# Layer norm's variance summed by TensorE over full squares, and root and reciprocal taken on 512 columns

## What was changed

The sum of the four tiles of squares moves from GpSimd to TensorE, as four accumulating products with the matrix of 1/512, which leave the variance on all partitions. ScalarE takes the root of 128x512 from PSUM into SBUF with eps as bias, VectorE takes its reciprocal in place, and the normalisation reads that from SBUF. The diagonal, its product, and the small steps on 128x4 are gone. PE's wait for the bank is now on the root instead of the normalisation.

```diff
-        diag = [acc[:, 0, :], acc[:, 1, :], rs[:, 0, :], rs[:, 1, :]]
+        std = [acc[:, 0, :], acc[:, 1, :], rs[:, 0, :], rs[:, 1, :]]
...
-            def sum_squares(b, ahead, t):
-
-                pool.wait_ge(sq_ready, b * NT + (ahead * NT + t + 1))
-                q = sq[t % 2]
-                nc.gpsimd.tensor_tensor(q[:, 0:2, :], q[:, 0:2, :], q[:, 2:4, :], ALU.add).then_inc(sq_half, 1)
-                pool.wait_ge(sq_half, b * NT + (ahead * NT + t + 1))
-                nc.gpsimd.tensor_tensor(q[:, 0, :], q[:, 0, :], q[:, 1, :], ALU.add).then_inc(sq_sum, 1)
...
             def layer_std(b, ahead, t):
-                r = rstd[:, 4 * t:4 * t + 4]
-                act.wait_ge(veps_ready, b * NT + (ahead * NT + t + 1))
-                nc.scalar.activation(r, r, ACT.Sqrt, scale=1.0 / C ** 2).then_inc(std_ready, 1)
+                act.wait_ge(var_ready, b * NT + (ahead * NT + t + 1))
+                nc.scalar.activation(std[t], ps[:, BANK_VAR[t % 2], :], ACT.Sqrt, bias=eps[:, :]).then_inc(std_ready, 1)
...
-            def layer_scale(b, ahead, t):
-
-                r = rstd[:, 4 * t:4 * t + 4]
-                dve.wait_ge(var_ready, b * NT + (ahead * NT + t + 1))
-                nc.vector.tensor_scalar(r, ps[:, BANK_VAR[t % 2], 0:4], EPS, None, ALU.add).then_inc(veps_ready, 1)
+            def layer_norm(b, ahead, t):
+
                 dve.wait_ge(std_ready, b * NT + (ahead * NT + t + 1))
-                nc.vector.reciprocal(r, r).then_inc(inv_ready, 1)
+                nc.vector.reciprocal(std[t], std[t]).then_inc(inv_ready, 1)
                 dve.wait_ge(inv_ready, b * NT + (ahead * NT + t + 1))
-                nc.vector.tensor_tensor(diag[t].rearrange("p (i c) -> p i c", c=P),
-                                        ident[:, :].rearrange("p (o c) -> p o c", o=1).to_broadcast([P, 4, P]),
-                                        r.rearrange("p (i o) -> p i o", o=1).to_broadcast([P, 4, P]),
-                                        ALU.mult).then_inc(diag_ready, 1)
-
-            def layer_norm(b, ahead, t):
-
-                dve.wait_ge(spread_ready, b * NT + (ahead * NT + t + 1))
                 for k in range(NK):
                     w = gb[:, k, t * W:(t + 1) * W]
-                    norm = nc.vector.scalar_tensor_tensor(out=w, in0=w, scalar=par[:, 0, k:k + 1], in1=ps[:, BANK_VAR[t % 2], :],
+                    norm = nc.vector.scalar_tensor_tensor(out=w, in0=w, scalar=par[:, 0, k:k + 1], in1=std[t],
                                                           op0=ALU.mult, op1=ALU.mult)
                 norm.then_inc(norm_ready, 1)
...
             def variance(b, ahead, t):
 
-                pe.wait_ge(sq_sum, b * NT + (ahead * NT + t + 1))
+                pe.wait_ge(sq_ready, b * NT + (ahead * NT + t + 1))
                 if t > 1:
-                    pe.wait_ge(norm_ready, b * NT + (ahead * NT + t - 1))
-                for j in range(4):
-                    last = nc.tensor.matmul(ps[:, BANK_VAR[t % 2], j:j + 1], sq[t % 2][:, 0, j * P:(j + 1) * P], avg_c[:, 0:1],
-                                            start=True, stop=True)
+                    pe.wait_ge(std_ready, b * NT + (ahead * NT + t - 1))
+                for k in range(NK):
+                    last = nc.tensor.matmul(ps[:, BANK_VAR[t % 2], :], avg_c[:, :], sq[t % 2][:, k, :], start=(k == 0),
+                                            stop=(k == NK - 1))
                 last.then_inc(var_ready, 1)
-
-            def spread(b, ahead, t):
-
-                pe.wait_ge(diag_ready, b * NT + (ahead * NT + t + 1))
-                nc.tensor.matmul(ps[:, BANK_VAR[t % 2], :], avg_c[:, :], diag[t], start=True, stop=True).then_inc(spread_ready, 1)
```

More of the change, by code:

```diff
@@ L207, in program @@
         gs = sb("gs", [P, NK])
-        rstd = sb("rstd", [P, KB])
+        eps = sb("eps", [P, 1])
         bn2 = sb("bn2", [P, KB, 6])
@@ L226, in program @@
         bias_ready = sem("bias_ready")
-        sq_half, sq_sum = sem("sq_half"), sem("sq_sum")
         x_in = [sem(f"x_in{k}") for k in range(NK)]
@@ L232, in program @@
         g_ready, mean_ready, dev_ready, sq_ready = sem("g_ready"), sem("mean_ready"), sem("dev_ready"), sem("sq_ready")
-        var_ready, veps_ready, std_ready, inv_ready = sem("var_ready"), sem("veps_ready"), sem("std_ready"), sem("inv_ready")
-        diag_ready, spread_ready = sem("diag_ready"), sem("spread_ready")
+        var_ready, std_ready, inv_ready = sem("var_ready"), sem("std_ready"), sem("inv_ready")
         norm_ready, xh_ready, xl_ready = sem("norm_ready"), sem("xh_ready"), sem("xl_ready")
@@ L435, in _ @@
         def _(pool):
-            for tile, value in ((ident, 0.0), (zero, 0.0), (ones, 1.0), (avg_c, 1.0 / C), (avg_g, 1.0 / GROUP)):
+            for tile, value in ((ident, 0.0), (zero, 0.0), (eps, EPS), (ones, 1.0), (avg_c, 1.0 / C), (avg_g, 1.0 / GROUP)):
                 nc.gpsimd.memset(tile[:, :], value).then_inc(const_set, 1)
-            pool.wait_ge(const_set, 5)
+            pool.wait_ge(const_set, 6)
             nc.gpsimd.affine_select(out=ident[:, :], in_=ident[:, :], compare_op=ALU.not_equal, fill=1.0, base=0,
@@ L444, in _ @@
                                     pattern=[[-GROUP, P // GROUP], [0, GROUP]], channel_multiplier=1).then_inc(const_set, 1)
-            pool.wait_ge(const_set, 6)
+            pool.wait_ge(const_set, 7)
             nc.gpsimd.affine_select(out=groups, in_=groups, compare_op=ALU.is_ge, fill=0.0, base=GROUP - 1,
@@ L477, in _ @@
                 nc.gpsimd.tensor_tensor(w_all[:, k, :], w_all[:, k, :], w_all_h[:, k, :], ALU.subtract).then_inc(w_lo, 1)
-            for t in range(3):
-                sum_squares(0, 0, t)
             def batch(b, final=False):
                 add_x(b, 0)
-                sum_squares(b, 0, 3)
                 for t in range(1, NT):
@@ L502, in batch @@
                     unit(slot, u)
-                if not final:
-                    for t in range(3):
-                        sum_squares(b, 1, t)
             with pool.Fori(0, BATCH - 1) as b:
@@ L626, in _ @@
             act.wait_ge(par_in, 80)
+            act.wait_ge(const_ready, 1)
             for k in range(NK):
@@ L906, in _ @@
             deviations(0, 0, 1)
-            layer_scale(0, 0, 0)
             deviations(0, 0, 2)
             layer_norm(0, 0, 0)
-            layer_scale(0, 0, 1)
             deviations(0, 0, 3)
@@ L914, in batch @@
             def batch(b, final=False):
-                layer_scale(b, 0, 2)
                 layer_norm(b, 0, 2)
-                layer_scale(b, 0, 3)
                 xn_lo(b, 0)
@@ L1002, in batch @@
                     residual(b, 3, 2)
-                    layer_scale(b, 1, 0)
                     deviations(b, 1, 2)
@@ L1006, in batch @@
                     layer_norm(b, 1, 0)
-                    layer_scale(b, 1, 1)
                     deviations(b, 1, 3)
@@ L1247, in _ @@
             mean(0, 0, 2)
-            spread(0, 0, 0)
             variance(0, 0, 1)
             mean(0, 0, 3)
-            spread(0, 0, 1)
             def batch(b, final=False):
                 variance(b, 0, 2)
-                spread(b, 0, 2)
                 variance(b, 0, 3)
-                spread(b, 0, 3)
                 pe.wait_ge(wq_in, b * (96 * HEADS) + 96)
@@ L1314, in batch @@
                     project_out(b, 3, 3)
-                    spread(b, 1, 0)
                     variance(b, 1, 1)
                     mean(b, 1, 3)
-                    spread(b, 1, 1)
             with pe.Fori(0, BATCH - 1) as b:
```

## The computation

```python
def _layernorm(x, gamma, beta):
    mu = jnp.mean(x, axis=-1, keepdims=True)
    var = jnp.var(x, axis=-1, keepdims=True)
    return (x - mu) * jax.lax.rsqrt(var + EPS) * gamma + beta
...
xn = _layernorm(xp, gamma1, beta1)          # xp: channels last
qkv = xn @ w_qkv + b_qkv                    # 8 heads
...                                         # softmax attention over 2048 positions
o = _layernorm(o, gamma2, beta2) @ w_out + b_out + xn
...
x = x + block(_gn(x))
```

## Baseline

| | |
|---|---|
| median of 3 runs | 3780.72 us |
| the profiled execution's own time | 3783.05 us |
| its span | 3781.2 us, 60021 instructions |
| busy: PE, VectorE, ScalarE, GpSimd | 3527.8, 3245.9, 2586.0, 2815.8 us |
| chain that ended last: PE, VectorE, issue, GpSimd, ScalarE | 63%, 12%, 12%, 7%, 2% of the span |
| VectorE, normalisation of blocks (L887), stretch 2800 to 2910 us | 16 instructions, mean 741 ns |
| VectorE, remainders (L895), the same stretch | 16 instructions, mean 1279 ns |
| VectorE, add of 128x4 (L821), whole span | 4 instructions, mean 162 ns |
| granted TensorE clock at 40 to 80, 80 to 120, 960 to 1000 us | 0.85, 0.73, 1.00 of full speed |

### Its profile

How to read it: one execution, slowest core, us unless ns; L and a number is a source line. 1 busy time by engine, 2 the same in 40 slices (tenths; PEclk the granted TensorE clock), 3 DMA queues, 4 the chain that set the end, 5 groups by cost and what they waited for, 6 DMA issues and landing times.

```text
span 3781.2 us, 60021 instructions
## 1 busy us (share of the span) xinstructions
PE 3527.8 (93%) x15968; PEld 2783.9 (74%) x15968; DVE 3245.9 (86%) x4413; ACT 2586.0 (68%) x3802; POOL 2815.8 (74%) x1228
## 2 busy tenths in 40 slices
PE   3999999998799999999879999999987999999997
PEld 1778888876578788887657878788765788888766
DVE  5888888898788888889878898988988888898995
ACT  2577777776367777777636777777753777777784
POOL 5588888886368888889446788888835788888892
PEclk8999999998899999999989999999998999999999
DMA  5322222223322222222332222222223222222222
GB/s 212 74 49 55 48 51 50 48 51 111 122 64 51 55 49 51 50 51 49 121 120 54 49 55 48 57 51 50 73 101 108 52 51 57 49 57 48 48 81 80
DMA packets 336237, 255.59 MB, mean 68 GB/s; under 512 B 227600, under 2 KB 252176, under 8 KB 332816
## 3 DMA queue, kind: packets, MB, share of 16 engines
q1 hardware_dynamic: 335888, 251.55, 26.4%
HBM read 86.02 MB, written 56.62 MB: 38 GB/s over the span
## 4 chain that ended last, share of the span: by engine, by line
PE 63%; DVE 12%; issue 12%; POOL 7%; ACT 2%; DMA 2%; SPq 0%; DVEq 0%; POOLq 0%; ACTq 0%
PE ps L1024 12%; PE ps L1043 9%; PE ps L1082 9%; PE ps L1083 8%; PE ps L1101 8%; PE ps L1102 8%; POOL pl L458 6%; DVE nm L711 3%; PE ps L1052 2%; DVE ps L728 2%; PE ps L1053 1%; PE ps L1219 1%; PE ps L1198 1%; PE ps L1200 1%; PE ps L1199 1%
## 5 line engine op out<-in xcount | busy, mean ns | idle before, releaser
L458 POOL TENSOR_TENSOR pl<-probs,ph 128x1024 fp32r<-128x1024 f32 x1024 | 2450.2, 2404 | 574.9 <-ACT ph L573 570.2
L711 DVE TENSOR_REDUCE nm<-ps 128x1 f32<-128x1024 f32 x1024 | 1246.9, 1219 | 253.1 <-PE ps L1043 250.1
L569 ACT ACTIVATE probs<-ps 128x512 f32<-128x512 f32 x2048 | 1108.7, 593 | 461.2 <-PE ps L1102 432.5
L573 ACT ACTIVATE ph<-probs 128x1024 fp32r<-128x1024 f32 x1024 | 1086.5, 1061 | 286.1 <-PE ps L1083 275.6
L1082 PE MATMUL ps<-ph,v_hl 128*128 128x512 f32 x2048 | 820.0, 400 | 36.3 <-POOL pl L458 20.9
L1101 PE MATMUL ps<-q_hh,k_hl 128*128 128x512 f32 x2048 | 808.6, 395 | 11.9 <-ACT probs L569 7.7
L1102 PE MATMUL ps<-q_lm,k_h 128*128 128x512 f32 x2048 | 805.1, 393 | 0.0
L1083 PE MATMUL ps<-pl,v_hl 128*128 128x512 f32 x2048 | 804.1, 393 | 0.0
L1043 PE MATMUL ps<-k_hl,q_hh 128*128 128x512 f32 x2048 | 666.7, 407 | 21.6 <-DVE nm L711 15.3
L732 DVE TENSOR_TENSOR ps<-ps,probs 128x512 f32<-128x512 f32 x896 | 626.8, 700 | 48.8 <-DVE ps L728 1.6
L728 DVE TENSOR_TENSOR ps<-ps,probs 128x512 f32<-128x512 f32 x896 | 620.2, 692 | 5.1 <-issue 2.2
(11 more groups left out here) (106 smaller groups left out, 3008.5 us busy)
## 6 DMA issues: line engine op xcount, KB each, us to landing
q_hh<-rs SPq DMA_DIRECT2D x224, 128.0 KB, 2.4
k_hl<-rs SPq DMA_DIRECT2D x224, 128.0 KB, 2.4
xb<-in_x_dram SPq DMA_DIRECT2D x16, 1024.0 KB, 8.3
w_halves<-w_scratch SPq DMA_DIRECT2D x128, 128.0 KB, 2.7
z_scratch<-xb SPq DMA_DIRECT2D x16, 1024.0 KB, 4.6
vt<-z_scratch SPq DMA_DIRECT2D x64, 256.0 KB, 3.1
out_dram<-vt SPq DMA_DIRECT2D x64, 256.0 KB, 3.1
ot_low<-ot SPq DMA_DIRECT2D x124, 128.0 KB, 2.2
```

What stands on the lines that cost most here:

```text
L458: nc.gpsimd.tensor_tensor(pl[:, u % 2, :], probs[:, u % 2, :], ph[:, u % 2, :], ALU.subtract).then_inc(pl_ready, 1)
L569: e = nc.scalar.activation(probs[:, u % 2, i * W:(i + 1) * W], ps[:, BANK_S[(2 * u + i + 64 * s) % 3], :], ACT.Exp, scale=SCALE).then_inc( ...
L573: nc.scalar.activation(ph[:, u % 2, :], probs[:, u % 2, :], ACT.Copy).then_inc(ph_ready, 1)
L711: nc.vector.tensor_reduce(nm4[:, q % 2, i, kc // 2:kc // 2 + 1], scores, op=ALU.max, axis=AX.X, negate=True).then_inc(mx_free, 1)
```

## On the chip

The edit cost 0.87% of the run time.

The changed kernel is slower: 3814.62 us (median of 4 runs, 3811.11 to 3815.19) against 3780.99 us (4 runs), ratio 1.0087, 95% interval 1.0075 to 1.0099, which is 33.6 us. Measured again with more rounds it took 3811.04 us (5 runs) against 3782.89 us (9 runs), ratio 1.0079, interval 1.0065 to 1.0093, 28.2 us. The profiled execution took 3811.11 us, its span is 3809.0 us, 27.8 us longer than before.

The account below looks back on a forecast made before the run. TensorE up to the end of the means, then VectorE, was taken to bound each batch boundary; three later batches at 9 us and an even first gave +27 us, trimmed to +24: 3805 us, 8 chances in 10 for 3785 to 3830.

Parts of the forecast that it names:

- GpSimd's two adds of squares: At batch boundaries: GpSimd's squares are no longer late, so removing its two adds buys a few microseconds, only before the first batch.
- The boundary between two batches: At each batch boundary: TensorE sets the time up to the end of the means, then VectorE, whose last remainders release the projections.
- The fourth mean comes 4.4 us later: TensorE, ahead of the fourth mean: two longer variances less one spread delay it and its deviations, 2 x 2.7 - 0.9 us.
- The reciprocal costs an estimated 3 us: VectorE, new reciprocal of 512 columns: 4 ns more per column than an add, 3 us; 0.6 us if like an add.
- The third normalisation: VectorE, third block: reading two SBUF operands beside GpSimd's add of x, its normalisation waits up to 4 us.
- About 9 us for each later batch: Later batches: last remainders end about 9 us later; 5 with a reciprocal of 0.6 us, 13 with one of 4.3 us.
- About even in the first batch: First batch: the earlier variance gives back some 4 us, so it ends about even, counted as 0 in the sum.
- Trimmed from 27 to 24 us for slack: Whole kernel: the sum 3 x 9 - 0 = +27 us, trimmed a little for slack to +24 us, 3805 us.
- The other side: Whole kernel: cheap reciprocal, early GpSimd adds, shorter chain, 9 less 2.4 us per batch, 3755 us; faster by over 0.2%: 0.15.

## Review

### Why the prediction was right in range and sign, and where its steps missed

The prediction said 3805 us (3785 to 3830), 24 us slower; it came out 28 to 34 us slower. A boundary, below, runs from the first deviations (the mean subtracted from the first block of a batch) to GpSimd's fill of rows that the batch's last remainders release; there are four, one ahead of each batch, and stages of attention between them.

**The main cause is the reciprocal of 512 columns on VectorE, 3.34 us each, four for each batch.** With it left out, the changed kernel took 3774.9 us against 3779.0 us of the kernel before: the whole loss is gone, and 4 us more. The second cause is the four products of the variance on TensorE; with three of the four left out (reciprocals kept) it took 3796.8 us. With both out, 3761.3 us.

Step by step:

- *GpSimd's two adds of squares cost only a few microseconds, and only in the first batch.* The trace of the kernel before agrees: TensorE's products of one column waited for them 4.66 and 1.55 us in the first batch and not at all in the later ones. No run took the adds away by themselves.
- *The boundary between two batches is set first by TensorE, up to the fourth mean, and then by VectorE.* Held: the chain of waits after is one row of PE up to the fourth mean (2892.59 us) and one of VectorE behind it.
- *The fourth mean comes 4.4 us later, and its deviations too.* The 4.4 us are not what the prices quoted beside them give: 3.68 less 0.79 us is 2.9 for each variance, and 4.9 us in all; 2.7 comes out only with the 3.44 us that such a group takes on the chain. The mean came 4.2 us later (25.35 against 21.12 us after the first deviations), the deviations only 3.6 us, since before they stood 0.65 us behind the diagonal on VectorE. What was overlooked is that the first reciprocal and normalisation end at the same moment, 2892.54 against 2892.59 us. With three of the four variance products left out, the deviations came only 2.7 us earlier and were then held by VectorE (fourth boundary 63.4 instead of 66.1 us); with the reciprocal gone, VectorE idled 3.47 us for the mean.
- *The reciprocal costs an estimated 3 us, between 0.6 and 4.3.* It took 3.34 us. The estimate took 4 ns more for each column than an add, from two instructions of four columns; on 512 columns that is 2.0 us on top of the 0.6 us taken for an add, 2.6 us, rounded up to 3. Measured over the long stretch, a further column costs (3344 - 178) / 508 = 6.2 ns. The Trainium skill, "VectorE: DVE Perf Modes", section "First, the fixed hardware budget", says that Reciprocal is an iterative divide with a repeat count of 8. A normalisation of 512 columns took 0.74 us here, so the trace shows 4.5 times the duration of an ordinary instruction, less than 8.
- *The third normalisation, now with two operands in SBUF, waits up to 4 us for GpSimd's add.* The mechanism held, the size was off: in the first and fourth batch the wait was 1.1 us (3.83 against 2.74), because the reciprocal in front of it, which reads one operand, runs beside the first 3.2 us of the add undisturbed. In the second and third batch it was nothing, since VectorE paused 2.6 us before the reciprocal, for a cause that stays open, and the add was over. With the reciprocal out the same four instructions took 7.00 us. With the reciprocal out and the root moved to PSUM they took 2.7 us beside the same add, and the kernel went from 3774.9 to 3765.4 us. The Trainium skill, "SBUF — State Buffer", section "Who interferes with whom", says that a VectorE instruction with two SBUF inputs contends with a GpSimd instruction that reads SBUF, and one with at most one such input does not; by that rule, these three durations agree.
- *About 9 us for each later batch.* The three later boundaries grew by 9.3, 9.4 and 8.9 us. That the figure fits so well is in part luck. Per boundary the three reciprocals behind the fourth deviations were 1.0 us dearer in sum than estimated, the wait for GpSimd was at least 2.9 us and the delay of the deviations 0.8 us smaller than stated, and two of the boundaries hold a pause of 2.6 us that was not foreseen. The prediction doesn't show how its terms were laid out to make 9 us.
- *About even in the first batch, where the earlier variance gives back 4 us.* It gave back 2.5 us up to the fourth deviations (19.7 against 22.2 us after the first), and the boundary grew by 1.4 us. Counted from the start of the span the last remainders were released at 110.47 and, profiled again, at 111.64 us, against 110.43 us before.
- *Trimmed from 27 to 24 us for slack.* There was none: the boundaries sum to 29.0 us more, twice (262.2 against 233.2 us). The trim moved the forecast away from the result. The remainder up to 33.6 us in the first comparison lies within the wander of the attention stages, 870 to 877 us each in every kernel; in the second comparison the difference was 28.2 us.
- *The other side: the kernel ends faster, 3755 us, if the reciprocal costs 0.6 us and GpSimd's adds end early.* The reciprocal took 3.34 us, and the adds were over before the third normalisation in the second and third batch only. Without any reciprocal the kernel was only 0.1% faster than before: its first boundary was 6.6 us shorter, but the three later ones were 0.8 to 2.0 us longer, as what went with the diagonal and the spread went to the later mean and to the collision with the add of x. With that collision out of the normalisation as well (root in PSUM) the kernel took 3765.4 us, 13.6 us less than before.

### What to carry to other kernels

Widening a small instruction to all columns to save a detour is priced by the time for one column of that very instruction: four columns of a reciprocal take 178 ns and look free, 512 take 3.34 us. Where two engines reach the same point within 0.05 us, the chain of waits names one of them only, and taking away either gives less than both: up to the fourth deviations the reciprocal alone gave nothing, the three products of each variance alone 2.7 us, both together 5.1 us. A move of an operand from PSUM to SBUF is a change of cost as well, if GpSimd works beside it: a group of four normalisations went from 2.7 to as much as 7.0 us.

### What the runs showed of the hardware that was not expected

A wait for GpSimd that is taken away at one place came back in part at the next: with the root in PSUM and the normalisation no longer standing (4.3 us gained), the remainders behind it stood 1.9 us longer, as GpSimd's adds ran back to back for 9.45 us. And the slow reciprocal hid most of GpSimd's add: with all sixteen reciprocals, 53.5 us of VectorE's time, left out, the four boundaries became 31.9 us shorter. In each later one the wait for the fourth mean (3.47 us) and the third normalisation's 7.00 us took back the rest, which in the second and third was lessened by the end of a pause of 2.6 us, whose cause stays open.
